# Linear attention on pairs of batches in the halves of the array, with the value and output weights multiplied first

**Profiler page.** How to read it: one execution, slowest core, us unless ns; L and a number is a source line. 1 busy time by engine, 2 the same in 40 slices (tenths; PEclk the granted TensorE clock), 3 DMA queues, 4 the chain that set the end, 5 groups by cost and what they waited for, 6 DMA issues and landing times.

```text
span 569.6 us, 12220 instructions
## 1 busy us (share of the span) xinstructions
PE 459.1 (81%) x3550; PEld 348.1 (61%) x3551; DVE 327.4 (57%) x1041; ACT 293.4 (52%) x455; POOL 285.0 (50%) x391
## 2 busy tenths in 40 slices
PE   3689999999998725999999934798536999899930
PEld 2433444444443624999999932455536999899920
DVE  5778887888874594444444428247584444444422
ACT  3353666665667424666666611545224666566600
POOL 4652655556555144677777622000054776777622
PEclk9875999999999855999999985799656999999975
DMA  4594533434313011111211222000011111112134
GB/s 116 153 197 129 136 105 99 133 106 121 120 43 110 1 78 24 40 48 48 51 48 48 48 92 76 0 1 0 1 79 26 47 49 48 43 50 50 43 102 139
DMA packets 29253, 40.53 MB, mean 71 GB/s; under 512 B 7161, under 2 KB 20025, under 8 KB 28969
## 3 DMA queue, kind: packets, MB, share of 16 engines
q1 hardware_dynamic: 23856, 29.45, 18.1%
q0 software_dynamic: 5248, 10.75, 7.6%
q10 hardware_dynamic: 120, 0.00, 0.0%
HBM read 27.20 MB, written 11.53 MB: 68 GB/s over the span
## 4 chain that ended last, share of the span: by engine, by line
PE 64%; DVE 14%; DMA 6%; issue 5%; POOL 4%; ACT 4%; ACTq 1%; SPq 0%; POOLq 0%; DVEq 0%
PE PS L431 10%; PE PS L423 10%; PE PS L439 10%; PE PS L1181 7%; PE PS L1217 7%; PE PS L1206 6%; DMA G<-xn_dram,gidx 3%; DVE XW L204 3%; PE PS L670 2%; DVE hs L1355 2%; DMA SCR<-y_dram 2%; POOL y_dram L582 2%; PE PS L414 2%; PE PS L1186 1%; PE PS L222 1%
## 5 line engine op out<-in xcount | busy, mean ns | idle before, releaser
L1099 ACT ACTIVATE SCR<-PS 128x1024 f32<-128x1024 f32 (+1 forms) x96 | 81.1, 881 | 56.6 <-PE PS L1206 54.7
L582 POOL DMA_INDIRECT y_dram<-ytile,sidx x78 | 80.0, 1025 | 54.9 <-PE PS L414 31.2
L531 DVE TENSOR_TENSOR hs<-hs,PS 128x512 f32<-128x512 f32 x78 | 53.6, 688 | 91.0 <-PE PS L431 91.0
L493 ACT ACTIVATE wcur<-WE 128x1024 f32 x78 | 82.6, 1059 | 43.5 <-PE PS L431 33.5
L575 POOL DMA_INDIRECT G<-xn_dram,gidx x78 | 80.3, 1030 | 28.5 <-issue 23.2
L1355 DVE CUSTOM_DVE_ANT_0 hs<-PS,later 128x384 bf16<-128x384 f32 (+1 forms) x128 | 76.5, 622 | 21.4 <-PE PS L1181 21.1
L423 PE MATMUL PS<-xt,wcur 128*128 128x128 f32 x624 | 84.6, 280 | 0.0
L431 PE MATMUL PS<-xt,wcur 128*128 128x128 f32 x624 | 83.8, 278 | 0.0
L439 PE MATMUL PS<-WE,hs 128*128 x624 | 82.6, 275 | 1.3 <-DVE ytile L547 1.3
L423 PEld LDWEIGHTS PS<-xt,wcur 128*128 128x128 f32 x624 | 78.2, 197 | 0.0
L431 PEld LDWEIGHTS PS<-xt,wcur 128*128 128x128 f32 x624 | 77.5, 195 | 0.1
(11 more groups left out here) (176 smaller groups left out, 620.8 us busy)
## 6 DMA issues: line engine op xcount, KB each, us to landing
QA<-q_dram SPq DMA_DIRECT2D x16, 288.0 KB
KA<-k_dram SPq DMA_DIRECT2D x48, 96.0 KB
SCR<-y_dram SPq DMA_DIRECT2D x16, 256.0 KB, 5.1
xn_dram<-XW SPq DMA_DIRECT2D x2, 1088.0 KB, 4.1
WE<-wg SPq DMA_DIRECT2D x8, 256.0 KB, 2.8
WE<-wu SPq DMA_DIRECT2D x8, 256.0 KB, 2.8
WE<-wd SPq DMA_DIRECT2D x8, 256.0 KB, 2.9
k_dram<-WE SPq DMA_DIRECT2D x12, 128.0 KB
```

The lines of the kernel that those rows point to most:

```text
L493: nc.scalar.activation(wcur[par][:, :], WGU[:, ds(off, 2 * HID)], ACT.Copy).then_inc(s["w"], 1)
L531: nc.vector.tensor_tensor(hs[par][:, :], hs[par][:, :], PS[:, 3 + par, :], ALU.mult).then_inc(s["h"], 1)
L582: nc.gpsimd.indirect_dma_start(y_dram[f], bass.IndirectOffsetOnAxis(sidx[:, n:n + 1], axis=0), ytile[n % 2][:, :], None, bounds_check=(2 * ...
L1099: nc.scalar.activation(PT[par][:, a0:a0 + na, SEG[kb]:SEG[kb] + n], src, ACT.Exp).then_inc(exp_done, 1)
```

**Timings so far.**

- median of 3 runs: 572.19 us (570.97 to 573.48)
- the profiled execution: 571.36 us, span 569.6 us
- PE busy: 459.1 us (81%)
- DVE busy: 327.4 us (57%)
- ACT busy: 293.4 us (52%)
- POOL busy: 285.0 us (50%)
- mean granted TensorE clock: 0.883

**Task.**

```python
def _L0_attn_b_ref(x, Wq, Wk, Wv, Wo):     # Wq, Wk, Wv are (64, 128), Wo is (128, 64)
    Q = jax.nn.elu(x @ Wq.T) + 1.0
    Kf = jax.nn.elu(x @ Wk.T) + 1.0
    V = x @ Wv.T
    KV_sum = jnp.cumsum(Kf[..., :, None] * V[..., None, :], axis=1)
    K_sum = jnp.cumsum(Kf, axis=1)
    num = jnp.einsum('bsk,bskm->bsm', Q, KV_sum)
    den = jnp.einsum('bsk,bsk->bs', Q, K_sum)[..., None]
    out = num / (den + 1e-06)
    return out @ Wo.T
...
x = x + _L0_attn_b_ref(_layernorm(x, axis=-1), L0_attn_b_Wq, L0_attn_b_Wk, L0_attn_b_Wv, L0_attn_b_Wo)
x = x + _L0_ffn_ref(_layernorm(x, axis=-1), L0_ffn_Wr, L0_ffn_Wg, L0_ffn_Wu, L0_ffn_Wd)
```

**Patch.** Two batches form a pair. The projection of queries (and of keys) of one batch writes the lower 64 output rows of a bank and that of the other the upper 64; the scores of the two batches use rows 0 to 63 and 64 to 127 of the same tiles. The matrix WV Wo^T is multiplied once, before the layer norm, so that the values already have 128 columns; the output rows of each block of 128 queries are then the sum of one to four products of score blocks with these values, and the numerator with its copy is gone. The order of the programs of TensorE, ScalarE and VectorE changes with it.

```diff
         mask_qk = sb("mask_qk", [P, P], bf16)
         WQK = sb("WQK", [P, 2 * D])
         WV = sb("WV", [P, D])
-        WQ2 = sb("WQ2", [P, 2, K2])
-        WK2 = sb("WK2", [P, 2, K2])
+        WQ2 = sb("WQ2", [P, K2])
+        WK2 = sb("WK2", [P, K2])
         WV2 = sb("WV2", [P, K2])
-        WO2 = sb("WO2", [P, D + 1])
+        WO2 = sb("WO2", [K2, D])
+        WVT = sb("WVT", [K2, D])
+        WVO = sb("WVO", [P, D])
         WR = sb("WR", [P, E])
         WE = sb("WE", [P, 3, E * HID])
         WGU = WE[:, 0:2].rearrange("p i n -> p (i n)")
...
-        AT = SCR[:, 14336:14336 + 2 * PCOLS].bitcast(f32)
-        NT = SCR[:, 16896:16896 + 2 * S].bitcast(f32)
-        V1 = sb("V1", [P, 2, BT, P])
-        la = {n: sem("la_" + n) for n in ("proj", "vproj", "relu", "exp", "feat", "v", "a", "diag", "rest", "num", "nt",
-                                          "fin", "den", "x")}
+        AT = [SCR[:, a:a + 4 * PCOLS].bitcast(f32).rearrange("p (i n) -> p i n", i=2) for a in (14336, 0)]
+        V1 = sb("V1", [P, 2, BT, D + 1])
+        la = {n: sem("la_" + n) for n in ("wvt", "wvt_copied", "wvo", "wvo_copied", "proj", "vproj", "relu", "exp", "feat", "v",
+                                          "a", "diag", "rest", "fin", "den", "x")}
+
+        def score_bank(kb):
+            return 4 if kb % 2 == 0 else 2
 
         def la_tensor(pe):
-            def project(b):
-
-                pe.wait_ge(xnt_ready, 8 + b + 1)
-                xb = XNT[:, S * b:S * b + S]
-                nc.tensor.matmul(PS[:, 2, :], WQ2[:, :, :].rearrange("p i k -> p (i k)"), xb, start=True, stop=True)
-                nc.tensor.matmul(PS[:, 3, :], WK2[:, :, :].rearrange("p i k -> p (i k)"), xb, start=True,
-                                 stop=True).then_inc(la["proj"], 1)
+            def value_weights():
+                nc.tensor.transpose(PS[0:K2, 4, 0:D], WV2[:, :], ident).then_inc(la["wvt"], 1)
+                pe.wait_ge(la["wvt_copied"], 1)
+                nc.tensor.matmul(PS[:, 5, 0:D], WVT[:, :], WO2[:, :], start=True, stop=True).then_inc(la["wvo"], 1)
+
+            def project(p):
+                pe.wait_ge(xnt_ready, 8 + 2 * p + 2)
+                if p:
+                    pe.wait_ge(la["diag"], BT * p)
+                    pe.wait_ge(la["rest"], 3 * p)
+                for a, W in enumerate((WQ2, WK2)):
+                    for i in range(2):
+                        xb = XNT[:, S * (2 * p + i):S * (2 * p + i) + S]
+                        last = nc.tensor.matmul(PS[K2 * i:K2 * i + K2, 2 + a, :], W[:, :], xb, start=True, stop=True)
+                last.then_inc(la["proj"], 1)
 
             def project_values(b):
-                if b:
-                    pe.wait_ge(la["v"], b)
+                if b == 0:
+                    pe.wait_ge(la["wvo_copied"], 1)
                 for t in range(BT):
-                    last = nc.tensor.matmul(PS[:, 0, K2 * t:K2 * t + K2], XNT[:, S * b + P * t:S * b + P * t + P],
-                                            WV2[:, :], start=True, stop=True)
+                    last = nc.tensor.matmul(PS[:, 6 + b if b < 2 else b - 2, D * t:D * t + D],
+                                            XNT[:, S * b + P * t:S * b + P * t + P], WVO[:, :], start=True, stop=True)
                 last.then_inc(la["vproj"], 1)
 
-            def scores(b):
-
-                pe.wait_ge(la["feat"], b + 1)
+            def scores(p):
+                pe.wait_ge(la["feat"], p + 1)
                 for kb in range(BT):
-                    if b or kb >= 2:
-                        pe.wait_ge(la["diag"], BT * b + kb - 1)
-                        if kb != 1:
-                            pe.wait_ge(la["rest"], 3 * b + max(kb - 1, 0))
+                    if kb >= 2 or p:
+                        pe.wait_ge(la["diag"], BT * p + kb - 1)
+                        pe.wait_ge(la["rest"], 3 * p + max(kb - 1, 0))
                     n = S - P * kb
-                    nc.tensor.matmul(PS[:, 4 + kb % 2, 0:n], FQK[:, 1, P * kb:P * kb + P], FQK[:, 0, P * kb:S],
-                                     start=True, stop=True).then_inc(la["a"], 1)
-
-            def numerator(b):
+                    for i in range(2):
+                        rows = slice(K2 * i, K2 * i + K2)
+                        last = nc.tensor.matmul(PS[:, score_bank(kb) + i, 0:n], FQK[rows, 1, P * kb:P * kb + P],
+                                                FQK[rows, 0, P * kb:S], start=True, stop=True)
+                    last.then_inc(la["a"], 1)
+
+            def output(p, i):
+                b = 2 * p + i
                 pe.wait_ge(la["v"], b + 1)
-                if b:
-                    pe.wait_ge(la["nt"], b)
-                for kb in range(BT):
-                    pe.wait_ge(la["diag"], BT * b + kb + 1)
-                    pe.wait_ge(la["rest"], 3 * b + min(kb + 1, 3))
-                    last = nc.tensor.matmul(PS[:, 1, P * kb:S], V1[:, b % 2, kb, :], AT[:, SEG[kb]:SEG[kb] + S - P * kb],
-                                            start=(kb == 0), stop=(kb == BT - 1), skip_group_check=True)
-                last.then_inc(la["num"], 1)
-
-            def output(b):
-                pe.wait_ge(la["nt"], b + 1)
                 if b:
                     pe.wait_ge(la["x"], b)
                 for qb in range(BT):
-                    last = nc.tensor.matmul(PS[:, 6 + qb // 2, (D + 1) * (qb % 2):(D + 1) * (qb % 2 + 1)],
-                                            NT[:, P * qb:P * qb + P], WO2[:, :], start=True, stop=True)
+                    pe.wait_ge(la["diag"], BT * p + qb + 1)
+                    if qb:
+                        pe.wait_ge(la["rest"], 3 * p + qb)
+                    for kb in range(qb + 1):
+                        c = SEG[kb] + P * (qb - kb)
+                        last = nc.tensor.matmul(PS[:, 6 + qb // 2, (D + 1) * (qb % 2):(D + 1) * (qb % 2 + 1)],
+                                                AT[p][:, i, c:c + P], V1[:, i, kb, :], start=(kb == 0), stop=(kb == qb),
+                                                skip_group_check=True)
                 last.then_inc(la["fin"], 1)
 
+            value_weights()
             ln_tensor(pe, 2, 0)
+            ln_tensor(pe, 2, 1)
             project(0)
-            ln_tensor(pe, 2, 1)
+            project_values(0)
+            project_values(1)
             ln_tensor(pe, 2, 2)
             ln_tensor(pe, 2, 3)
-            pe.wait_ge(xnt_ready, 12)
-            project_values(0)
-            for b in range(B):
-                scores(b)
-                if b + 1 < B:
-                    project(b + 1)
-                if b:
-                    output(b - 1)
-                if b + 1 < B:
-                    project_values(b + 1)
-                numerator(b)
-            output(B - 1)
+            scores(0)
+            project(1)
+            project_values(2)
+            project_values(3)
+            pe.wait_ge(la["v"], 2)
+            output(0, 0)
+            output(0, 1)
+            scores(1)
+            output(1, 0)
+            output(1, 1)
 
         def la_scalar(act):
-            def exponential(b):
-
-                act.wait_ge(la["proj"], b + 1)
+            def exponential(p):
+
+                act.wait_ge(la["proj"], p + 1)
+                if p:
+                    act.wait_ge(la["feat"], p)
                 nc.scalar.activation(RN, PS[:, 2:4, :], ACT.Relu, scale=-1.0).then_inc(la["relu"], 1)
-                act.wait_ge(la["relu"], b + 1)
+                act.wait_ge(la["relu"], p + 1)
                 nc.scalar.activation(FE, RN, ACT.Exp, scale=-1.0).then_inc(la["exp"], 1)
 
             def values(b):
                 act.wait_ge(la["vproj"], b + 1)
                 if b >= 2:
-                    act.wait_ge(la["num"], b - 1)
-                nc.scalar.activation(V1[:, b % 2, :, 0:K2], PS[:, 0, 0:BT * K2].rearrange("p (t m) -> p t m", m=K2),
+                    act.wait_ge(la["fin"], b - 1)
+                nc.scalar.activation(V1[:, b % 2, :, 0:D],
+                                     PS[:, 6 + b if b < 2 else b - 2, :].rearrange("p (t m) -> p t m", m=D),
                                      ACT.Copy).then_inc(la["v"], 1)
 
-            def scores(b):
+            def scores(p):
 
                 for kb in range(BT - 1):
-                    act.wait_ge(la["diag"], BT * b + kb + 1)
+                    act.wait_ge(la["diag"], BT * p + kb + 1)
                     n = S - P * kb
-                    nc.scalar.activation(AT[:, SEG[kb] + P:SEG[kb] + n], PS[:, 4 + kb % 2, P:n],
+                    bank = score_bank(kb)
+                    nc.scalar.activation(AT[p][:, :, SEG[kb] + P:SEG[kb] + n], PS[:, bank:bank + 2, P:n],
                                          ACT.Copy).then_inc(la["rest"], 1)
 
             load_table(ACT.Exp)
             exponential(0)
-            ln_scalar_copy(act, 2, B - 2)
-            ln_scalar_copy(act, 2, B - 1)
+            act.wait_ge(v1_ones, 1)
             values(0)
```

(88 more changed lines are left out.)

**Forecast.** TensorE was taken to bound the linear attention's steady part, 8.5 us a batch; pairs at 10 us against 16 end the stage 11 us earlier, less 1.5 us for pairing and clock: 562.7 us, 8 in 10 between 559.0 and 568.0.

**Effect.** The kernel now needs 1.5% less time.

The kernel takes 563.82 us in the median (562.31 to 565.29, 4 runs) against 572.84 us before on the same chips (4 runs): ratio 0.9852, 95% interval 0.982 to 0.9883. The forecast was 562.7 us. The profiled execution took 562.73 us, with a span of 561.0 us and a mean granted clock of 0.882 (before: 0.883).

What follows compares the result with a forecast made beforehand.

Steps and rivals of the forecast that it cites:

- That halves run together: Projections and scores of the linear attention: column halves, and row halves too, share the array, as four 32-column tiles already do.
- That TensorE bounds the steady part: Linear attention's steady part: one batch follows the next every 8.5 us, TensorE busy 7.58 of 8 us at full clock.
- Prices of a pair: TensorE's work per pair: projections 1.7, values 1.7, scores 2.1, outputs 4.4 us; 10 us against 16 for two batches.
- its allowance of 1.5 us: Taken off the 11 us gain for imperfect pairing and a clock of 0.50 to 0.67 that lasts longer.
- the forecast's 374: Start of the second pair's scores in the layout, at 374 to 378 us, after its features at 370.
- 361 as before: Start of the first scores in the layout, at 361 us, unchanged from before.
- The wait before each second output: Second output of a pair waits until VectorE has added the first, some 1.5 us.
- The forecast's layout: Pieces of the linear attention laid out in time, VectorE's statistics, scaling and two outputs ending about 393 us, 11 us earlier.
- Nothing behind the stage: After the linear attention: no gain counted, only the stage's 11 us less 1.5 us.
- The slower side: TensorE idles more, clock stays 0.50, halves run one after another, matmul 28 to over 40 us: 574 us; slower 0.03.

**Why the prediction was right, and which of its steps missed.**

The main cause: the two batches of a pair really share the array, each in its half, in the projections of queries and keys and in the scores. With the change otherwise as it is but both batches in the same half, the kernel took 571.83 us against 563.82 us, and the kernel before took 571.98 us beside it. So the rest of the change, the folded weights and the new order, gains nothing by itself. Scoring all four batches took 10.1 us busy in one half and 5.5 us in two; a projection of two batches took 3.62 and 1.94 us.

- **That halves run together: right.** The forecast argued from the softmax attention, where four 32-column tiles share the array, that column halves would run together, and only supposed it for row halves. Both hold, for a factor of 1.87 in the projections and 1.84 (10.1 / 5.5) in the scores. With the scores alone put back in one half the kernel took 566.25 us, 2.4 us more than the change, with intervals that overlap; its stage was 2.9 us longer. The projections bring the rest, 3.0 us by the stages of the traces and 5.6 us by the medians.
- **That TensorE bounds the steady part: only just, and that mattered.** The forecast took it to mean that less work on TensorE is less time. For one batch at a time that step fails. The fold takes 0.9 us a batch off TensorE, yet alone, batch by batch, it gave 571.39 us against 571.98 us, no gain that can be measured (ratio 0.9976 to 1.001), because a serial chain of scores, projection, Relu, Exp, features and scores of 8.3 us stood right behind the 8.5 us of TensorE. The pairs in halves without the fold gave 569.34 us, 3.0 us. Together they gave 9.0 us: pairing runs the serial chain once for two batches, and then TensorE's work counts again. The parts don't add up; each uncovers the other's limit. Two batches took 17.0 us before, 16.6 us with the fold alone, 16.5 us with pairs alone, 17.7 us with the whole change but both batches in one half, and 14.55 us with the whole change. That makes the fold worth at most some 2 us a pair once the halves are shared, so 4 us in all. The rest of the 5.5 us between 569.34 and 563.82 us is in part the clock, which in the profiled executions rose later without the fold (0.50 from 360 to 365 us, with the fold 0.95) and cost some 2 us at the start of the stage. Why it rose later wasn't tested.
- **Prices of a pair: all a little too low.** At full clock the projections took 1.94 us (forecast 1.7), the values 1.98 (1.7), the scores 1.77 and 0.98, so 2.75 (2.1), the output rows 2.3 to 2.5 each (2.2). That is 11.4 us a pair where the forecast had 10, and two pairs use up more than its allowance of 1.5 us.
- **Waits inside the scores: not in the forecast.** The third score block waits until the diagonals and copies of the first have left their banks, and what follows the fourth waits likewise. TensorE stood 0.82 and 0.75 us in the first pair and 1.19 us in the second, 2.8 us in all. Each of these pieces now serves two batches: a diagonal took 0.44 us where one batch's took 0.30, and the longest copy 0.82 us. That is one reason why the second pair's scores started at 377.15 us and not at the forecast's 374; another is that the first scores started at 362.60 us, where the forecast wrote "361 as before" and the trace of before has 361.95. These rows are the kernel after's, in its timeline:

```profile
362.60 1.77 PE L682 MATMUL PS<-SCR 64*128 64x512 f32 x8
365.19 0.98 PE L682 MATMUL PS<-SCR 64*128 64x256 f32 x8 [0.82 <-ACT SCR L745]
366.92 1.08 PE L662 MATMUL PS<-XNT,WQ 128*64 128x512 f32 x4 [0.75 <-ACT SCR L745]
...
380.12 0.98 PE L682 MATMUL PS<-SCR 64*128 64x256 f32 x8 [1.19 <-ACT SCR L745]
```

- **The wait before each second output: right in kind, one mis-sized.** The forecast put 1.5 us on the second output of a pair waiting until VectorE has added the first. It was 1.66 us in the first pair. In the second pair it was 4.45 us, since VectorE did two statistics and two scalings before it added. The clock fell behind it, a granted 0.59 from 388.0 to 392.0 us, so that the last output took 4.06 us instead of 2.43. With the addition of batch 2 moved ahead of that work the wait was 1.68 us, the clock stayed at 1.00, the last output took 2.5 us, and the stage was 1.7 us shorter. It was not shorter still because VectorE's own work then filled its last 11.6 us (382.1 to 393.7). The forecast's layout ended the stage 11 us earlier, or 9.5 us with its allowance; it became 7.6 us shorter.
- **Nothing behind the stage: missed, and that was luck.** The forecast let the rest of the kernel be as before. It became 2.2 us shorter in the profiled executions, 1.7 of it in the wait ahead of the routing, where TensorE transposes and multiplies at whatever clock it is granted: the same eight routing records took 1.72 us before and 0.96 us after. The clock fell at a different point, before the wait (0.50 from 403.5 to 409.4 us) in the one, and in it (0.71 from 397.4 to 399.0, 0.50 behind) in the other. This isn't a lasting property of the change. The kernel with only the scores in one half has the same order and the same late last output (4.63 us behind a wait of 4.39 us), and its wait ahead of the routing was 5.64 us, at 0.50; with both in one half it was 4.15 us, and with the earlier addition 5.65 us. What decides where the clock falls wasn't tested. So that the total, 9.0 us, comes close to the forecast's 9.5 is partly two misses that offset each other.
- **The slower side didn't come.** It needed halves that run one after another and a clock that stays low; the halves ran together, and the clock was 1.00 from 365 to 385 us. With both batches in one half the kernel is only as slow as before (571.83 us), not slower, with the clock at 1.00 from 360 to 390 us.

**What to carry to other kernels.**

In this kernel two matmuls that use 64 rows or 64 output columns each cost little more than one when consecutive instructions are put in different halves (1.94 us for four of 512 columns); in the same half they cost two (3.62 us). Before work is taken off the busiest engine, add up the serial chain from one step's result to the next one's start: here it was within 0.2 us of TensorE's 8.5 us a batch, and so 0.9 us a batch saved on TensorE brought nothing until two batches went through the chain together and shared the array. When two outputs share a buffer, free the first before work that is less urgent: it took the wait from 4.45 to 1.68 us and the stage from 62.0 to 60.3 us, though the intervals of the whole times overlap.

**What the runs showed of the hardware.**

- A 64-row or 64-column matmul lasts as long as a full one. At full clock a record of 512 columns took 594 ns (median) with 128 output columns before the change and 592 to 603 with 64 after it; the longest score record was 697 ns with 128 rows and 693 ns with 64. The gain lies only in sharing.
- Changing between full-height, row-half and column-half matmuls showed no gap that the profile could resolve: in the kernel after, the scores in row halves start at 377.15 us, and the full-height output rows ahead of them end at 377.22; the full-height values start at 368.79 us, and the column-half projections end at 368.86. These ends are modelled by the profiler, so a cost below some 0.1 us would not be seen. The Trainium skill, "TensorEngine Tiling (Array Packing)", section "Key Properties", says that a change of mode drains the array. These rows show no cost of it beyond that.
- A gap of 4.5 us in TensorE's work in the stage after was followed by 4 us at a granted 0.59 and cost 1.6 us on 20 records. Behind a gap of 1.68 us before the same 20 records the clock stayed at 1.00 and they took 2.5 us.
- Executions of one kernel differ with the clock: the kernel with both batches in one half ran from 567.12 to 574.68 us, with mean granted clocks of 0.888 and 0.872 at these ends.
